# Products of values and output weights for two heads at once, in two column groups of TensorE

## The diff under test

`vw` is still called twice per pair, but each call now makes two batches for both heads: four matmuls with 64 weight columns each, head 2k into partitions 0 to 63 and head 2k+1 into 64 to 127 of the same bank. What lies in the bank then has the layout of VW, and one copy of 128x512 per call does it: ScalarE copies the first call's bank (`vw_first`), VectorE the second's (`vw_second`). A ring slot of weights is free when both calls of its pair are done.

```diff
             def vw(h, w, layer=0):
-                pe.wait_ge(vT_out, h + 1)
+                half = w % 2
+                h1, w1 = h - half, w - half
+                pe.wait_ge(vT_out, h1 + 2)
                 if layer == 1:
-                    pe.wait_ge(vw_even_out, h - 1)
-                    pe.wait_ge(vw_odd_out, h - 1)
-                elif layer == 2 and h == H - 1:
+                    pe.wait_ge(w_in[w1 + 1], (h1 - w1) * 4 + 16)
+                if layer == 1:
+                    pe.wait_ge((vw_first_out, vw_second_out)[half], h1)
+                elif layer == 2 and half:
                     pe.wait_ge(ac_out, H)
-                elif some(h):
-                    pe.wait_ge(vw_even_out, h)
-                    pe.wait_ge(vw_odd_out, h)
-                for pair_of in range(2):
-                    at = slice(pair_of * P, (pair_of + 1) * P)
-                    last = mm(vw_ps(layer, w)[:, pair_of], vT[:, w, at], ring[w][:, W_O:], skip_group_check=True)
+                elif half:
+                    pe.wait_ge(vw_first_out, h1 + 2)
+                elif some(h1):
+                    pe.wait_ge(vw_second_out, h1)
+                for j in range(2):
+                    at = slice((2 * half + j) * S2, (2 * half + j + 1) * S2)
+                    for head in range(2):
+                        last = mm(vw_ps(layer, w)[S2 * head:S2 * head + S2, j], vT[:, w1 + head, at], ring[w1 + head][:, W_O:],
+                                  skip_group_check=True)
                 last.then_inc(vw_mm, 1)
...
-            def vw_odd(h, hp, w, layer=0):
+            def vw_first(h, hp, layer=0):
                 act.wait_ge(vw_mm, h + 1)
-                rows_to = slice(S2 * (w % 2), S2 * (w % 2) + S2)
-                nc.scalar.copy(VW[rows_to, 1::2, hp, :].rearrange("p b a d -> p b (a d)"), vw_ps(layer, w)[S2:P])\
-                    .then_inc(vw_odd_out, 1)
+                nc.scalar.copy(VW[:, 0:2, hp, :].rearrange("p b a d -> p b (a d)"), vw_ps(layer, 0))\
+                    .then_inc(vw_first_out, 2)
...
-            def vw_even(h, hp, w, layer=0):
-                dve.wait_ge(vw_mm, h + 1)
-                rows_to = slice(S2 * (w % 2), S2 * (w % 2) + S2)
-                nc.vector.tensor_copy(VW[rows_to, 0::2, hp, :].rearrange("p b a d -> p b (a d)"),
-                                      vw_ps(layer, w)[0:S2]).then_inc(vw_even_out, 1)
+            def vw_second(h, hp, layer=0):
+                dve.wait_ge(vw_mm, h + 2)
+                nc.vector.tensor_copy(VW[:, 2:4, hp, :].rearrange("p b a d -> p b (a d)"), vw_ps(layer, 1))\
+                    .then_inc(vw_second_out, 2)
...
                 # tile0, ScalarE
                 if next_tile:
-                    vw_odd(h1, hp, w1)
-                    vw_even0(h1, hp, w1)
+                    vw_first(h1, hp)
                 pT0_copy(i, 3)
                 ac_copy(h2, bass.ds(h2, 1), w2)
-                if next_tile:
-                    vw_odd(h2, hp, w2)
-                else:
+                if not next_tile:
                     first_exp(0)
...
                 # tile0, VectorE
-                    vw_even(h2, hp, w2)
+                    vw_second(h1, hp)
...
                 # first_tile, VectorE
-                for j in range(2):
-                    vw_even(heads + j, bass.ds(HP - 1, 1), w + j, 1 if layer else 2)
+                vw_second(heads, bass.ds(HP - 1, 1), 1 if layer else 2)
...
                 # SyncE, reload of a ring slot
-                sp.wait_ge(vw_mm, h - SLOTS + 1)
+                sp.wait_ge(vw_mm, (h - SLOTS) // 2 * 2 + 2)
```

More of the change, by code:

```diff
@@ L284, in build @@
         key_terms = nc.dram_tensor("key_terms", (SLOTS, CK), F32).ap()
-        vw_mm, vw_even_out, vw_odd_out = (sem(n) for n in ("vw_mm", "vw_even_out", "vw_odd_out"))
+        vw_mm, vw_first_out, vw_second_out = (sem(n) for n in ("vw_mm", "vw_first_out", "vw_second_out"))
         bias_added, out_bias_mm, out_bias_done, xbias_done = (
@@ L359, in head_round @@
                 for w in range(SLOTS):
-                    sp.wait_ge(vw_mm, SLOTS * (r - 1) + w + 1)
-                    sp.wait_ge(bias_added, SLOTS * (r - 1) + w + 1)
+                    if w % 2 == 0:
+                        sp.wait_ge(vw_mm, SLOTS * (r - 1) + w + 2)
+                        sp.wait_ge(bias_added, SLOTS * (r - 1) + w + 2)
                     sp.dma_start(ring[w][:], heads_d[bass.ds(SLOTS * r + w, 1), :, 0:W_MAT].rearrange('a p c -> p (a c)'))\
@@ L670, in hT_out_of @@
                                          scale=ln_all[:, at + c:at + c + 1]).then_inc(hT_out, 1)
-            def vw_even0(h, hp, w):
-                act.wait_ge(vw_mm, h + 1)
-                rows_to = slice(S2 * (w % 2), S2 * (w % 2) + S2)
-                nc.scalar.copy(VW[rows_to, 0::2, hp, :].rearrange("p b a d -> p b (a d)"), vw_ps(0, w)[0:S2])\
-                    .then_inc(vw_even_out, 1)
             def high0(h, w):
@@ L727, in tile0 @@
                 else:
-                    vw_odd(h1, hp, w1, 2)
-                    vw_odd(h2, hp, w2, 2)
+                    vw_first(h1, hp, 2)
             act.wait_ge(bqs_done, 1)
@@ L741, in _ @@
             pT0_copy(0, 0)
-            vw_odd(0, bass.ds(0, 1), 0)
+            vw_first(0, bass.ds(0, 1))
             pT0_copy(0, 1)
@@ L747, in _ @@
             pT0_copy(0, 3)
-            vw_odd(1, bass.ds(0, 1), 1)
             nc.scalar.copy(ctx0h[:], ctxT[:]).then_inc(ctx0_hi, 1)
@@ L847, in pair1 @@
                 if not last:
-                    vw_odd(h, hp, w, 1)
+                    vw_first(h, hp, 1)
                     kT_copies(h + 2, after, 1)
@@ L853, in pair1 @@
                 if not last:
-                    vw_odd(h + 1, hp, w + 1, 1)
                     vT_copies(h + 2, after, 1)
@@ L858, in pair1 @@
                 if last:
-                    for j in range(2):
-                        vw_odd(h + j, hp, w + j, 1)
+                    vw_first(h, hp, 1)
             def high(h, w):
@@ L1135, in _ @@
             dve.wait_ge(hcols0_in, 16)
-            vw_even(0, bass.ds(0, 1), 0)
             dve.wait_ge(bv_in, 16)
@@ L1148, in _ @@
             sub0(1, 1, 0)
-            vw_even(1, bass.ds(0, 1), 1)
+            vw_second(0, bass.ds(0, 1))
             dve.wait_ge(ctx0_hi, 1)
@@ L1282, in pair1 @@
                     bias_v_add(h + j, w + j, 1)
-                    vw_even(h + j, hp, w + j, 1)
+                    if j:
+                        vw_second(h, hp, 1)
                     if split:
@@ L1787, in pair @@
                                     turn_o0(TILES - 1, 1, last_oT0_ps)
-                                pe.wait_ge(vw_even_out, heads)
-                                pe.wait_ge(vw_odd_out, heads)
+                                pe.wait_ge(vw_first_out, heads)
+                                pe.wait_ge(vw_second_out, heads)
                         elif not last:
```

## The program it belongs to

```python
qh = (q_in @ wq + bq).reshape(b, q_len, H, K)      # H = 16, K = 128
kh = (kv_in @ wk + bk).reshape(b, t, H, K)         # kv_in: the context, t = 64
vh = (kv_in @ wv + bv).reshape(b, t, H, K)
kh = jnp.concatenate([kh, bias_k rows], axis=1)
vh = jnp.concatenate([vh, bias_v rows], axis=1)
weights = jax.nn.softmax(jnp.einsum('bqhk,bthk->bhqt', qh, kh) / scale, axis=-1)
ctx = jnp.einsum('bhqt,bthk->bqhk', weights, vh).reshape(b, q_len, H * K)
return ctx @ wo + bo                               # wo: (H * K, D), D = 256
```

## The kernel as it stood

| | |
|---|---|
| median of 3 runs | 366.42 us |
| the profiled execution's time / its span | 366.23 / 364.4 us |
| TensorE matmul busy (share of the span), records | 353.0 us (97%), 2196 |
| TensorE weight load busy | 277.0 us (76%) |
| VectorE busy | 274.4 us (75%) |
| ScalarE busy | 210.5 us (58%) |
| the chain that ended last, by engine | PE 77%, DVE 11%, ACT 4%, issue 3% |
| TensorE granted clock | 1.0 throughout |

### One profiled run, no edit

The page is one execution under the profiler, slowest core; times in us unless marked ns, Lnnn a source line. Parts: engine busy times, 40 slices in busy tenths (PEclk is TensorE's granted clock), DMA queues, the critical chain, the costliest instruction groups (busy, mean ns, idle before and its releaser), DMA issues.

```text
span 364.4 us, 6651 instructions
## 1 busy us (share of the span) xinstructions
PE 353.0 (97%) x2196; PEld 277.0 (76%) x2196; DVE 274.4 (75%) x448; ACT 210.5 (58%) x425; POOL 80.9 (22%) x154
## 2 busy tenths in 40 slices
PE   8999999999999999999999999999999999999996
PEld 7778878878886666666788888975567656789896
DVE  1797998998997987988864586557888897584551
ACT  3477778778876533544577777753544538553320
POOL 1040514514524024111110100000111142426000
PEclk9999999999999999999999999999999999999999
DMA  7990530530501506000021657601000000000001
GB/s 228 362 215 39 175 117 2 173 115 0 176 0 66 214 13 212 19 0 0 0 59 36 192 180 227 176 3 58 2 0 0 0 1 2 0 3 29 31 0 58
DMA packets 19896, 28.98 MB, mean 80 GB/s; under 512 B 6528, under 2 KB 15520, under 8 KB 19488
## 3 DMA queue, kind: packets, MB, share of 16 engines
q1 hardware_dynamic: 18784, 28.55, 25.0%
q10 hardware_dynamic: 1088, 0.12, 0.2%
HBM read 27.58 MB, written 1.08 MB: 79 GB/s over the span
## 4 chain that ended last, share of the span: by engine, by line
PE 77%; DVE 11%; ACT 4%; issue 3%; POOL 2%; DMA 1%; DVEq 0%; POOLq 0%; ACTq 0%
PE bank L1356 30%; PE s_banks L1356 18%; PE s_banks L1361 5%; PE s_banks L1362 5%; PE s_banks L1363 5%; PE bank L1424 3%; PE bank L1707 3%; PE bank L1362 2%; PE bank L1363 2%; PE bank L1361 2%; DVE mx L1168 1%; DVE sm L1177 1%; DVE sx L1164 1%; DMA BQ<-key_terms 1%; ACT pxm L768 1%
## 5 line engine op out<-in xcount | busy, mean ns | idle before, releaser
L1356 PE MATMUL bank<-VW,pT 128*128 128x256 f32 (+1 forms) x256 | 59.7, 385 | 2.4 <-ACT pT L781 1.6
L1356 PE MATMUL s_banks<-AC,hT 128*128 (+1 forms) x124 | 56.2, 594 | 0.5 <-ACT hT L668 0.5
L1356 PEld LDWEIGHTS bank<-VW,pT 128*128 128x128 f32 x256 | 47.2, 190 | 12.3 <-issue 2.8
L1356 PEld LDWEIGHTS s_banks<-AC,hT 128*128 128x128 f32 x124 | 23.1, 190 | 23.1 <-issue 21.7
L446 POOL TENSOR_TENSOR ve<-mv,eps 128x1 f32<-128x1 f32 x20 | 5.8, 288 | 151.7 <-DVE mv L921 151.7
L1356 PE MATMUL bank<-ring,vT 128*128 128x256 f32 x128 | 33.0, 382 | 1.5 <-issue 1.4
L775 ACT ACTIVATE pxm<-pxm,rs 128x64 f32<-128x64 f32 x56 | 14.9, 339 | 23.4 <-DVE rs L1179 23.4
L781 ACT COPY pT<-bank 128x512 f32<-128x512 f32 x32 | 17.4, 588 | 18.4 <-PE bank L1707 18.3
L661 ACT COPY VW<-bank 64x512 f32 (+1 forms) x32 | 18.7, 583 | 15.1 <-PE bank L1356 14.9
L768 ACT ACTIVATE pxm<-pxm 128x1040 f32<-128x1040 f32 x14 | 15.0, 1074 | 20.0 <-DVE pxm L1172 20.0
L1356 PEld LDWEIGHTS bank<-ring,vT 128*128 128x128 f32 x128 | 22.2, 190 | 4.6 <-issue 2.7
(11 more groups left out here) (178 smaller groups left out, 887.2 us busy)
## 6 DMA issues: line engine op xcount, KB each, us to landing
ring<-in_heads_dram SPq DMA_DIRECT2D x20, 512.0 KB, 3.6
ring<-in_heads_dram SPq DMA_DIRECT2D x24, 256.0 KB, 3.0
BQ<-key_terms SPq DMA_DIRECT2D x8, 512.0 KB, 4.0
fc<-in_fc_dram SPq DMA_DIRECT2D x2, 1024.0 KB, 6.0
X<-in_x_tok_dram SPq DMA_DIRECT2D x1, 1024.0 KB, 9.7
out_dram<-X SPq DMA_DIRECT2D x8, 128.0 KB, 1.9
xT<-in_xT_dram SPq DMA_DIRECT2D x1, 768.0 KB, 10.9
rows<-in_rows_dram SPq DMA_DIRECT2D x4, 128.0 KB, 8.2
```

The costliest lines, as they stand in the source:

```text
L1356: return nc.tensor.matmul(out, lhsT, rhs, start=(k == 0), stop=(k == n - 1), **kw)
```

## Timing with the edit

The kernel now needs 1.5% more time.

The changed kernel takes 371.62 us (371.23 to 372.46, four runs) against 366.38 us before in the same comparison: a ratio of 1.0148, 95% interval 1.0129 to 1.0166, so 5.2 us slower. The profiled execution spans 369.8 us.

The account below looks back on a forecast made before the run. The prediction took TensorE to bound the kernel where the change acts. From 366.4 us it added 7.8 for narrow-matmul excursions and subtracted 2.8 and 1.4 for saved waits, forecasting 370.0 us, range 364.5 to 374.0.

Parts of the forecast that it names:

- TensorE bounds both stages: In both stages that make VW, the chain of waits runs on TensorE's matmuls; shorter copies count only where TensorE waits.
- some 16 and 5 left over: Other copies saved, some 16 us of ScalarE and 5 of VectorE, were claimed not to be waited for.
- the two column groups run at once: In the VW calls, eight narrow records would probably take 0.86 us, as four full-width ones do.
- The passages: VW calls going in and out of narrow matmuls: about 29 excursions at 0.27 us, +7.8 us.
- The waits saved in the tiles: First attention's tiles: second VW call waits for one ScalarE copy, not two; 0.4 us in seven tiles, -2.8 us.
- the joins: Where the VW stage joins attention, TensorE waits for one VectorE copy less: -0.7 us, twice, -1.4 us.
- The gain of the copies: TensorE waits saved by fewer copies: -2.8 us in the first attention's tiles, -1.4 us where VW joins attention.

## Afterwards

### Why the prediction was right, and where its sizes were off

The main cause of the 5.2 us is TensorE's passage from full-width to 64-column matmuls and back. Each passage costs about 0.35 us: in the second attention's VW stage one VW call to the next takes 3.50 us instead of 3.14, and the stage 58.6 us instead of 53.1. The kernel before with only its VW matmuls narrowed, all copies as they were, took 371.5 us. With the new copies and full-width matmuls it took 364.3 us.

That the cost belongs to the passage and not to the matmul follows from three measurements. Two calls run one after the other took 1.88 us, singly 1.01 each, so eight more narrow records (a record is one matmul entry of the trace; each fp32 matmul shows as two) cost 0.87 us, just what four full-width ones cost (0.86). With the calls of that stage put in pairs, so that the same matmuls make about half as many passages, the kernel took 370.2 us, 1.4 us less than the changed kernel (0.6 of it may be a late ring load that did not occur there); in another order, where a keys product then met its weights not yet split, it took 371.3 us. And eight full-width records per call, as many as the change has, left the time at 366.9 us. The Trainium skill (TensorEngine Tiling (Array Packing), Tiling Modes, Key Properties) says that changing the tiling mode, as opposed to the tile, drains TensorE. The traces agree with it. Behind a full-width call the next weight load starts 0.64 us after the call, before the 0.86 us of its four records are over; behind a narrow call it starts 1.01 us after it, when its eight records are through, and at the same moment as its own matmul. The first two lines are from the kernel before, the others from the changed one.

```profile
205.89 1.03 PE L1356 MATMUL bank<-ring,vT 128*128 128x256 f32 x4
206.53 0.19 PEld L1361 LDWEIGHTS s_banks<-ctxTh,wh 128*128 128x128 f32 x1
...
246.17 1.08 PE L1340 MATMUL bank<-ring,vT 128*64 128x256 f32 x8
247.18 0.19 PEld L1345 LDWEIGHTS s_banks<-ctxTh,wh 128*128 128x128 f32 x1 [0.39 <-issue]
247.18 0.38 PE L1345 MATMUL s_banks<-ctxTh,wh 128*128 128x256 f32 x1
```

Point by point:

- That TensorE bounds both stages held: 32 copies fewer, 20 us of ScalarE and VectorE together (13.3 and 6.7, where the prediction had some 16 and 5 left over), were worth 2.0 us where TensorE did not pay for them.
- That the two column groups run at once held: eight more narrow records in 0.87 us, where one after the other they would have taken 1.72 (twice the 0.86 us of four full-width ones). The Trainium skill (TensorEngine Tiling (Array Packing), Performance Considerations, When to Use Tiling) gives two-fold column tiling for 64 columns; here that only makes good what halving the width loses, as the 128 columns were full before.
- The passages were put at 7.8 us, 29 of 0.27. Measured on top of the new copies the narrow matmuls cost 7.3 us. The single passage was too cheap at 0.27 (0.35 where it stands alone) and the count too high, for two reasons. In four of the seven tiles of the first attention the second call comes right ahead of 32-column matmuls, which have their own passage already, and costs about 0.15 us (0.10 on the way in, 0.05 up to the next product). And from one tile's first VW call to the next the narrow matmuls cost 0.7 us, two full passages, in two of five stretches (13.78 to 14.48 us), but 0.0 to 0.2 in the other three, where with full-width matmuls TensorE had waited for VectorE, which it does not in the changed kernel. That the two errors nearly cancel in this term is luck.
- The waits saved in the tiles were put at 2.8 us, and the joins at 1.4. With full-width matmuls all copies together gained 2.0 us. This is the term that was mis-sized. In the tiles 0.5 us per pair of calls was saved, a little more than the 0.4 assumed, but in three tiles TensorE then waited 0.26 to 0.29 us for VectorE's split of other weights, and little or nothing of the gain was left there. At the joins nothing came: from the scores to the first weights @ VW of the second attention it is 5.84 us before, 5.95 with the new copies and full-width matmuls. The prediction took 0.89 us in which the weight load sat idle there for a wait of TensorE. But eight scores ahead of it, begun at 248.74 us and 0.43 us apart, kept TensorE's matmuls going until 252.2 us, VectorE's copy ended at 252.3, and the product that waited for it began at 252.42 (timeline before):

```profile
248.74 3.60 PE L1356 MATMUL s_banks<-AC,hT 128*128 128x512 f32 x8
252.42 1.97 PE L1356 MATMUL bank<-VW,pT 128*128 128x256 f32 x8
```

- Adding the terms was a further error: they overlap. With narrow matmuls TensorE reaches the second call of a tile later, and the old copies are then done; so the new copies, worth 2.0 us with full-width matmuls, are worth nothing with narrow ones (371.6 with, 371.5 without).
- A ring load that landed late was not foreseen. In the changed kernel's trace it held TensorE up once, by 0.6 us. The second attention's VW stage is 0.6 us shorter with narrow matmuls and the old copies and reloads (58.0), which fits; that the reload's later wait is its cause was not tried by itself, and with full-width matmuls and the same waits it did not occur.

The forecast of 370.0 us was 1.6 us under the measured time. The gain of the copies, 2.2 us too large, accounts for it, with the passages 0.5 us too dear the other way. This takes the copies first; taken the other way round the narrow matmuls cost 5.1 us (371.5 against 366.4) and the copies bring nothing.

### What to carry to other kernels

Before splitting a full-width matmul into column groups to get a better output layout, count the passages it makes between full-width and narrow matmuls on a busy TensorE; a trace that holds any narrow product gives the price, by its own time and that of the products on either side. If the split is wanted, put the narrow products next to each other, and look at what then moves forward and meets its inputs unfinished. And a wait that is removed on one engine is only worth its length as long as that engine isn't slowed by the same change.

### What the runs showed of the hardware

Two column groups overlap fully: 0.109 us per 64-column record of 256 streamed columns ((1.88 - 1.01) / 8), half of the 0.215 us of a full-width one (0.86 / 4). The changed kernel's timeline, looked at in very short windows, shows the eight records of a call starting two at a time, at 207.38, 207.65, 207.87 and 208.08 us; these are the first two and the last two:

```profile
207.38 0.44 PE L1340 MATMUL bank<-ring,vT 128*64 128x256 f32 x2
...
208.08 0.39 PE L1340 MATMUL bank<-ring,vT 128*64 128x256 f32 x2
```

And the price of a passage is nearly the same for two groups of 64 columns (0.35 us) as for four of 32 (0.34 us in the kernel before: 0.57 instead of 0.43 for eight 32-column records, and 1.06 instead of 0.86 for the four full-width ones behind them).
